# Max pass of a causal attention: diagonal pieces of four heads side by side in one PSUM bank, small pieces of several heads sharing a bank

**Profile.** How to read it: one execution, slowest core, us unless ns; L and a number is a source line. 1 busy time by engine, 2 the same in 40 slices (tenths; PEclk the granted TensorE clock), 3 DMA queues, 4 the chain that set the end, 5 groups by cost and what they waited for, 6 DMA issues and landing times. The chain is left out here.

```text
span 2448.5 us, 41562 instructions
## 1 busy us (share of the span) xinstructions
PE 2145.0 (88%) x12805; PEld 1304.4 (53%) x12805; DVE 1512.9 (62%) x3217; ACT 1024.6 (42%) x1517; POOL 647.4 (26%) x959
## 2 busy tenths in 40 slices
PE   5699999999999999999999999859986998999890
PEld 4334453453444444444444444347865887888680
DVE  3577768768767767777777777163223544544463
ACT  1216636636636635645645546611112433433110
POOL 2103213113113113113212111115761101000676
PEclk9769999999999999999999999969998999999995
DMA  3515514514514514425424431144664333332786
GB/s 106 130 30 119 109 55 95 144 49 103 133 55 107 128 47 116 117 49 119 120 55 116 105 77 58 51 156 153 214 217 155 112 120 129 108 102 92 226 252 199
DMA packets 185408, 283.42 MB, mean 116 GB/s; under 512 B 22940, under 2 KB 152604, under 8 KB 178972
## 3 DMA queue, kind: packets, MB, share of 16 engines
q1 hardware_dynamic: 170876, 245.30, 36.3%
q0 software_dynamic: 14336, 35.67, 4.8%
HBM read 145.79 MB, written 135.00 MB: 115 GB/s over the span
## 5 line engine op out<-in xcount | busy, mean ns | idle before, releaser
L1007 DVE TENSOR_REDUCE mx<-sm 128x1 f32<-128x512 f32 (+3 forms) x1536 | 764.0, 549 | 134.6 <-PE sm L600 126.1
L817 ACT ACTIVATE prob<-st 128x1024 f32<-128x1024 f32 (+3 forms) x768 | 582.3, 811 | 369.3 <-PE st L645 368.9
L597 PE MATMUL sm<-ka,qa 96*128 96x512 bf16 (+3 forms) x1536 | 489.3, 347 | 44.5 <-DVE mx L1007 20.3
L894 POOL TENSOR_SCALAR_AFFINE_SELECT prob<-prob 128x256 f32<-128x256 f32 x512 | 207.8, 412 | 812.7 <-ACT prob L817 808.4
L645 PE MATMUL st<-qa,ka 99*128 99x512 bf16 (+3 forms) x1536 | 377.5, 335 | 30.9 <-ACT prob L817 12.5
L597 PEld LDWEIGHTS sm<-ka,qa 96*128 96x128 bf16 x1536 | 147.1, 99 | 420.7 <-DVE mx L1007 304.3
L660 PE MATMUL pv<-prob,v 128*32 128x512 f32 (+3 forms) x3072 | 332.6, 505 | 1.4 <-POOL prob L894 1.0
L600 PE MATMUL sm<-maskb,identb 128*128 128x128 bf16 x1024 | 235.8, 231 | 0.0
L645 PEld LDWEIGHTS st<-qa,ka 99*128 99x128 bf16 x1536 | 129.5, 100 | 138.2 <-ACT prob L817 38.2
L570 PE MATMUL st<-big,w_qk 128*128 128x512 f32 x384 | 170.0, 602 | 7.0 <-DVE big L974 6.5
L877 POOL TENSOR_TENSOR parts<-res,parts 128x512 bf16<-128x512 f32 x64 | 74.0, 1156 | 365.3 <-ACT parts L778 266.0
(11 more groups left out here) (198 smaller groups left out, 3191.3 us busy)
## 6 DMA issues: line engine op xcount, KB each, us to landing
qk_parts<-parts SPq DMA_DIRECT2D x64, 384.0 KB, 3.2
ka<-qk_parts SPq DMA_DIRECT2D x192, 128.0 KB, 7.4
queues<-zero SPq DMA_DIRECT2D x32, 640.0 KB, 3.7
xg<-queues SPq DMA_DIRECT2D x40, 512.0 KB, 4.1
expert_out<-eo SPq DMA_DIRECT2D x40, 512.0 KB, 2.9
qa<-qk_parts SPq DMA_DIRECT2D x32, 384.0 KB, 5.4
h_rows<-hx SPq DMA_DIRECT2D x8, 1024.0 KB, 4.4
qa<-qk_parts SPq DMA_DIRECT2D x32, 256.0 KB, 5.6
```

The source lines that it names most:

```text
L597: ins = pe.matmul(sm[:, max_bank(k), 0:w], qa[0:AUG, slot, hh, P * i:P * (i + 1)], ka[0:AUG, slot, hh, k0:k0 + w], start=True, stop=not diag)
L817: a(prob[:, n % 4, :, off:BANK], st[:, 2 * p:2 * p + 2, off:BANK], ACT.Exp).then_inc(a_exp.sem, 1)
L894: nc.gpsimd.affine_select(out=at, in_=at, compare_op=ALU.is_ge, fill=0.0, base=0, pattern=[[0, 2], [1, P]], channel_multiplier=-1).then_in ...
L1007: nc.vector.tensor_reduce(mx[:, hh, kk:kk + 1], sm[:, max_bank(k), 0:w], AX.X, ALU.max, negate=True).then_inc(m_dve.sem, 1)
```

**Old kernel.**

| | before |
|---|---|
| time, median of 3 (lowest to highest) | 2446.29 us (2445.76 to 2446.78) |
| profiled execution: time, span | 2450.2 us, 2448.5 us |
| busy TensorE matmul (PE) | 2145.0 us, 88% of the span, 12805 instructions |
| busy VectorE (DVE) | 1512.9 us, 62%, 3217 instructions |
| busy ScalarE (ACT) | 1024.6 us, 42% |
| mean granted TensorE clock | 0.936 of full speed |

**Reference program.**

```python
scores = jnp.einsum('bhqd,bhkd->bhqk', q, k) * scale
causal = jnp.tril(jnp.ones((t, t), dtype=bool))
scores = jnp.where(causal[None, None], scores, -jnp.inf)
att = jax.nn.softmax(scores, axis=-1)
y = jnp.einsum('bhqk,bhkd->bhqd', att, v)
```

**Change tried.** The max pieces are cut anew. The diagonal 128x128 pieces of the four heads of one query tile lie side by side in one bank: the mask goes in first, as one matmul of 512 columns (the mask repeated four times), and four score matmuls of 128 columns add to it. What is left of each row below 512 columns goes without mask, several heads to a bank where they fit (4 x 128, 2 x 256, 1 x 384), and the whole 512-column pieces stay as they were. A reduction of VectorE gives one column per head of the bank. `mx` has three places per row, filled once with a large number where no piece writes, and one reduction replaces the copy and the minimum of `max_end`. A unit has 38 pieces instead of 48; their order changes, and a step takes 4, 3 or 2 of them instead of 4.

```diff
+EACH = [(hh,) for hh in range(UH)]
+SIDE = {w: [tuple(range(x, x + n)) for x in range(0, UH, n)] for w, n in ((P, 4), (2 * P, 2), (3 * P, 1))}
+DIAGS = [(SIDE[P][0], i, P * i, P, 0) for i in range(TILES)]
+WIDE = [(heads, i, 0, BANK, 1) for i in range(4, TILES) for heads in EACH]
+SMALL = [(heads, i, 0, P * i, 1) for i in range(1, 4) for heads in SIDE[P * i]]
+SMALL += [(heads, i, BANK, P * i - BANK, 2) for i in range(5, TILES) for heads in SIDE[P * i - BANK]]
+MAX_COUNT = [4, 3, 2, 2, 4, 4, 4, 4, 4, 3, 2, 2]
+MAX_FROM = [sum(MAX_COUNT[:s]) for s in range(NS + 1)]
+MAXES = MAX_FROM[NS]
+TURN_AT, TURN_STEP = MAX_FROM[1], 1
+diags, rest = iter(DIAGS), iter(SMALL + WIDE)
+MAX_ORDER = [next(diags) if n == 2 else next(rest) for n in MAX_COUNT for _ in range(n)]
...
             def max_block(u, slot, k):
-                hh, kk = MAX_ORDER[k]
-                i, k0, w = MAX_BLOCKS[kk]
+                heads, i, k0, w, part = MAX_ORDER[k]
...
-                diag = k0 + w == P * (i + 1)
-                ins = pe.matmul(sm[:, max_bank(k), 0:w], qa[0:AUG, slot, hh, P * i:P * (i + 1)], ka[0:AUG, slot, hh, k0:k0 + w],
-                                start=True, stop=not diag)
-                if diag:
-                    ins = pe.matmul(sm[:, max_bank(k), w - P:w], identb[:], maskb[:], start=False, stop=True)
+                if part == 0:
+                    pe.matmul(sm[:, max_bank(k), :], identb[:], maskb[:].unsqueeze(1).to_broadcast([P, UH, P]),
+                              start=True, stop=False)
+                for x, hh in enumerate(heads):
+                    ins = pe.matmul(sm[:, max_bank(k), w * x:w * (x + 1)], qa[0:AUG, slot, hh, P * i:P * (i + 1)],
+                                    ka[0:AUG, slot, hh, k0:k0 + w], start=part > 0, stop=part > 0 or x == len(heads) - 1)
                 ins.then_inc(m_pe.sem, 1)
...
-                    blocks = [k for k in range(MAX_PER * s, MAX_PER * (s + 1)) if left >= 2]
+                    blocks = [k for k in range(MAX_FROM[s], MAX_FROM[s + 1]) if left >= 2]
...
+            nc.vector.memset(mx[:], BIG).then_inc(const_made, 1)
...
-                nc.vector.tensor_reduce(mx[:, hh, kk:kk + 1], sm[:, max_bank(k), 0:w], AX.X, ALU.max, negate=True).then_inc(m_dve.sem, 1)
+                nc.vector.tensor_reduce(mx[:, heads[0]:heads[-1] + 1, i, part],
+                                        sm[:, max_bank(k), 0:w * len(heads)].rearrange("p (h k) -> p h k", k=w),
+                                        AX.X, ALU.max, negate=True).then_inc(m_dve.sem, 1)
...
-                nc.vector.tensor_copy(nmax[:, :, 0:x], mx[:, :, 0:x]).then_inc(t_dve.sem, 1)
-                tt(nmax[:, :, x:], mx[:, :, x:2 * x], mx[:, :, 2 * x:], ALU.min).then_inc(t_dve.sem, 1)
+                nc.vector.tensor_reduce(nmax[:], mx[:], AX.X, ALU.min).then_inc(t_dve.sem, 1)
```

More of the change, by code:

```diff
@@ L236, in _ @@
                     ins.then_inc(eff_made, 1)
[L242 to L250, removed]
+EACH = [(hh,) for hh in range(UH)]
[4 more added lines that the diff above has]
+SMALL += [(heads, i, BANK, P * i - BANK, 2) for i in range(5, TILES) for heads in SIDE[P * i - BANK]]
+ROW_PARTS = 3
+BIG = 3.0e38
 STEPS = [(c, j) for c in range(2) for j in range(4 * (c + 1))]
@@ L256 @@
 LAST_OF = {s: c for s, (c, j) in enumerate(STEPS) if j == 4 * (c + 1) - 1}
-TURN_AT = 4
+MAX_COUNT = [4, 3, 2, 2, 4, 4, 4, 4, 4, 3, 2, 2]
+assert len(MAX_COUNT) == NS
+MAX_FROM = [sum(MAX_COUNT[:s]) for s in range(NS + 1)]
[3 more added lines that the diff above has]
+MAX_ORDER = [next(diags) if n == 2 else next(rest) for n in MAX_COUNT for _ in range(n)]
+assert sorted(MAX_ORDER) == sorted(DIAGS + WIDE + SMALL)
 TURN_BANK = 1
 max_bank = lambda k: k % 3 if k < TURN_AT else (2, 0)[k % 2] if k < TURN_AT + 4 else (k - 7) % 3
-MAX_AFTER, held = [], {max_bank(k): k - MAXES for k in range(MAXES)}
+MAX_AFTER, held = [], {max_bank(k): k - MAXES for k in range(MAXES - 3, MAXES)}
 for k in range(MAXES):
@@ L267 @@
     held[max_bank(k)] = k
-assert MAX_AFTER[TURN_AT + 4] == "turn"
-MAX_PER = MAXES // NS
-assert MAX_PER * NS == MAXES and MAX_PER == 4
+assert TURN_AT == 4 and MAX_AFTER[TURN_AT + 4] == "turn"
 def alone(eng, sem, value, waited):
@@ L319, in towers @@
         prob = sb("prob", [P, 4, 2, BANK])
-        mx = sb("mx", [P, UH, len(MAX_BLOCKS)])
+        mx = sb("mx", [P, UH, TILES, ROW_PARTS])
         nmax = sb("nmax", [P, UH, TILES])
@@ L347, in towers @@
         t_pe = Steps(sem("turn_pe"), ["t"])
-        t_dve = Steps(sem("turn_dve"), ["cp", "mn", "hi", "res", "mid", "lo"])
+        t_dve = Steps(sem("turn_dve"), ["mn", "hi", "res", "mid", "lo"])
         m_stored, m_loaded = Moves(sem("m_stored")), Moves(sem("m_loaded"))
@@ L609, in maxima @@
                 pe.wait_ge(const_loaded, 16 * 5)
-                pe.wait_ge(const_made, 6)
+                pe.wait_ge(const_made, 7)
                 for u in range(2):
@@ L668, in attend @@
                 for s in range(NS):
-                    blocks = [k for k in range(MAX_PER * s, MAX_PER * (s + 1)) if left >= 2]
+                    blocks = [k for k in range(MAX_FROM[s], MAX_FROM[s + 1]) if left >= 2]
                     for p in range(2):
                         scores(s, p)
-                        if s * MAX_PER == TURN_AT and p == 0 and left:
+                        if s == TURN_STEP and p == 0 and left:
                             if left >= 2:
@@ L915, in _ @@
             nc.vector.tensor_copy(maskb[:], maskf[:]).then_inc(const_made, 1)
-            dve.wait_ge(const_made, 6)
+            dve.wait_ge(const_made, 7)
             def norm_stats(steps, run, src, tiles):
@@ L1003, in max_block @@
             def max_block(u, k):
-                hh, kk = MAX_ORDER[k]
-                w = MAX_BLOCKS[kk][2]
+                heads, i, _, w, part = MAX_ORDER[k]
                 dve.wait_ge(m_pe.sem, m_pe.by(f"m{k}", u))
-                nc.vector.tensor_reduce(mx[:, hh, kk:kk + 1], sm[:, max_bank(k), 0:w], AX.X, ALU.max, negate=True).then_inc(m_dve.sem, 1)
+                nc.vector.tensor_reduce(mx[:, heads[0]:heads[-1] + 1, i, part],
+                                        sm[:, max_bank(k), 0:w * len(heads)].rearrange("p (h k) -> p h k", k=w),
+                                        AX.X, ALU.max, negate=True).then_inc(m_dve.sem, 1)
             def max_end(u):
                 dve.wait_ge(m_dve.sem, m_dve.by(f"m{MAXES - 1}", u))
-                x = BANK // P
-                nc.vector.tensor_copy(nmax[:, :, 0:x], mx[:, :, 0:x]).then_inc(t_dve.sem, 1)
-                tt(nmax[:, :, x:], mx[:, :, x:2 * x], mx[:, :, 2 * x:], ALU.min).then_inc(t_dve.sem, 1)
+                nc.vector.tensor_reduce(nmax[:], mx[:], AX.X, ALU.min).then_inc(t_dve.sem, 1)
                 dve.wait_ge(t_dve.sem, t_dve.by("mn", u))
@@ L1065, in attend @@
                 for s in range(NS):
-                    if s * MAX_PER == TURN_AT and left:
+                    if s == TURN_STEP and left:
                         max_parts(u + 1)
-                    for k in range(MAX_PER * s, MAX_PER * (s + 1)):
+                    for k in range(MAX_FROM[s], MAX_FROM[s + 1]):
                         if left >= 2:
```

**Estimate beforehand.** The prediction took TensorE to set the pace in attention, VectorE close behind. About 3 us from the two lone max passes and 6 us from bank waits made 9 us: 2437 us, range 2424 to 2447 us.

**After the run.**

| | before | after |
|---|---|---|
| time, median of 7 (lowest to highest) | 2446.29 us (2439.07 to 2448.89) | 2434.03 us (2427.16 to 2436.76) |
| profiled execution: time, span | 2450.2 us, 2448.5 us | 2435.93 us, 2434.2 us |
| busy PE, DVE, ACT | 2145.0, 1512.9, 1024.6 us | 2122.0, 1493.2, 1036.9 us |
| instructions PE, DVE | 12805, 3217 | 12805, 2866 |

What follows compares the result with a forecast made beforehand.

Steps and rivals of the forecast that it cites:

- For TensorE the change is neutral: TensorE in each attention unit: still 80 matmuls and 22,528 columns, the same number of each width; only their order moves.
- Ten reductions a unit save 47 us of VectorE time: VectorE's max reductions: ten fewer a unit at 148 ns fixed cost, 1.5 us a unit, mostly off the path.
- The two lone max passes, which have no attention beside them, give 3 us: Max passes of the first two units, at granted clock 0.50 with VectorE nearly full: about 3 us saved.
- A third of TensorE's 20.3 us of waits for a bank will go, 6 us: TensorE's idle time ahead of the max matmuls, put down to VectorE: about a third of 20.3 us saved, 6 us.
- The strongest way to the other side: Steps with two diagonal banks: TensorE waits 0.3 us more in 30 units, 9 us, 2455 us; slower by over 0.2%: 0.11.

**Why the prediction was right, and where its reasons were not.**

The time, 2434.03 us, lies in the range of 2424 to 2447 us, and the direction held. The forecast gain was 9 us and the measured one 12 us, but that they are close is luck in good part: 6 of the 9 us were to come from a wait that grew, and the largest terms of the measured gain stand nowhere in the forecast. A unit below is the attention of four heads of one sequence, four units to a sequence; its max pass finds the highest score of each row ahead of it, in pieces that TensorE writes into PSUM banks and VectorE reduces. The program runs the sequences 1 to 5 in a loop; at its jump back the units 7, 11, 15 and 19 end and the units 8, 12, 16 and 20 begin.

- **"For TensorE the change is neutral": right.** The kernel has 12805 TensorE instructions before and after, and a unit at full clock takes 30.24 us before and 30.39 us after. The whole change is worth nothing where TensorE runs at full clock without a break: with the loop written out, so that the units 8, 12, 16 and 20 ran at a granted clock of 1.00 throughout, these four took 121.0 us in the kernel before and 121.6 us in the new one.
- **"Ten reductions a unit save 47 us of VectorE time": mis-sized, though the sum used it for the two lone max passes alone.** The fixed part was taken from durations (148 ns). The durations did fall by 44 us in sum, but VectorE's busy time in reductions fell only from 764.0 to 745.2 us, 59 ns for each of 320 reductions, since neighbouring reductions overlap in the records. The trace before could have shown it: back to back, the next reduction starts 198 ns after one of 128 columns and 598 ns after one of 512, which leaves a fixed part of 198 - (598 - 198)/3 = 65 ns. The Trainium skill ("Perfetto Trace Analysis", section "Optimizing Scalar/DVE Operations") says that the profiled latency of an instruction is about twice its engine-busy overhead, because half of it overlaps with the next one. The trace agrees in kind (148 ns by durations, 59 ns busy, a factor of 2.5); the 125 ns busy that the page gives for PSUM do not show in it.
- **"The two lone max passes, which have no attention beside them, give 3 us": right in size, half by its reason.** They went from 25.5 to 24.0 us and from 26.2 to 25.1 us, 2.6 us in all, and the first exponential came 2.3 us earlier. With the reductions put back head by head they took 24.9 and 25.5 us, so the ten reductions account for 1.3 us. Neither fewer reductions nor fewer banks are required for the rest: with the pieces of the kernel before reordered, each in its own bank with its own reduction, the passes took 24.0 and 24.6 us, and with the same pieces in shared banks 23.4 and 24.0 us.
- **"A third of TensorE's 20.3 us of waits for a bank will go, 6 us": wrong.** The row rose to 27.6 us, and it was 29.5 us in the fastest kernel with the loop (2423.48 us), so it is no measure of the time. In its place the traces show two other terms. The four first units behind the loop's jump fell from 133.9 to 127.6 us, and the seven last units of a sequence, with the projections behind them, from 531.1 to 525.0 us; a second pair of traces gave 132.1 to 127.1 and 530.2 to 524.7 us.
- **The strongest way to the other side (diagonal banks make TensorE wait, 9 us): it did not decide, but the diagonal banks are no help.** The old pieces with their own masks, sharing banks, took 2426.17 us: 8 us less than the change (0.9898 to 0.9929 of the kernel before, against 0.9930 to 0.9964).

**The main cause of the measured outcome** is that the ends and starts of sequences at the loop's jump got shorter. Of the 14.3 us between the two profiled spans, 6.3 us lie in the four units behind the jump and 3.6 us in the four that end behind it (324.1 to 320.5 us), and in a second pair of traces 5.0 and 3.2 of 10.5 us; the rest is spread over the start of the attention (2.3 us), the end of the loop (1.8 us) and smaller terms, of which 2.2 us are a router product with the same instructions at a higher granted clock, and the experts took 3.0 us back. Around the jump TensorE stood still twice, 1.65 and 1.83 us at one start before the change and 1.12 and 2.07 us after, and its clock then fell to half in four of four starts before and in three of four after. The four units behind the jump ran at half clock for 23.7 us before and 13.6 us after. Their time goes with this in the other kernels too: 123.5 us with 3.4 us at half clock (the old pieces in shared banks, a reduction for each head), 131.8 us with 23.8 us (the new kernel with the reductions put back). From the first exponential of the first unit to that of the last the time at half clock did not fall (75.1 us in both first traces, 64.9 and 68.3 us in the second ones); it moved away from these starts.

With the loop written out the kernel before took 2422.70 us and the new one 2417.36 us, so that 7 of the 12 us are gone by medians (the intervals, 0.9889 to 0.9928 and 0.9866 to 0.9917 of the looped kernel before, overlap, so what is left is not clear of noise). In the unrolled kernel before, the four units behind the jump took 121.0 us instead of 133.9 us and the four that end behind it 317.3 us instead of 324.1 us. Beside the waits at the jump the profile's instruction queues moved 4 or 5 packets of 8 or 16 KB at every such start of the two kernels, and none there with the loop written out.

What in the change shortens these starts is shown only in part. In the new cut the gain goes with the reductions: with those of the small pieces put back head by head, every matmul as in the new kernel, the time was 2445.65 us, 0.9992 (0.9982 to 1.0003) of the kernel before. But 3.8 us of that loss lie in units where the change had gained nothing, and the four units that end behind the jump kept their gain (320.4 us). In the old cut (the pieces of the kernel before, each diagonal with its own mask) it goes with order and banks: with matmuls, reductions and their order the same, the old pieces in shared banks took 2423.48 us and in banks of their own 2484.74 us, and merging the reductions there (2426.17 us) brought nothing. That pair shows what sharing is worth in that order, at full clock too (30.25 against 31.39 us for one unit); it does not show how sharing shortens the starts at the jump.

Open is why the ten reductions matter in the new cut and not in the old one. Put back in the new cut, nine of a unit's reductions stand in its first step, just ahead of the turn of the maxima (TensorE transposes them), and the starts behind the jump took 131.8 us instead of 127.6 us; that these two belong together was argued, not tried. Nor was the new cut tried with a bank for every piece. That the last units of a sequence gain more with the loop (6.1 us) than with the loop written out (523.7 to 521.5 us, 2.2 us) can be placed, but not explained: the four that end behind the jump gain 3.6 us with it and 1.2 us without, and the one at the loop's end 1.8 us and 0.3 us.

**What to carry to other kernels.**

Where one engine fills small banks and another empties them, count the handoffs: with three banks, sharing them between small pieces was worth 61 us in one order, while ten reductions a unit alone were worth nothing there. Read the fixed cost of an instruction from the distance of two that stand back to back, not from their durations. Before summing savings over a loop, compare its iterations: a unit behind the jump took 33.5 us and one outside the loop 30.2 us, and a change that moved nothing at full clock gained most of its 12 us at the jump. Try the loop written out first: it was worth 22 us to the kernel before, more than the change.

**What was not expected of the hardware.**

- Behind a jump back TensorE stood still for 0.9 to 2.1 us at each of the eight starts read (four before, four after the change), in a wait that the profile puts down to nothing six times ("issue") and to VectorE twice, with 4 or 5 transfers of the instruction queues around it, and often a fall of the granted clock to half behind it (means of 0.72 to 0.86 over 12 us). With the loop written out there were no such transfers there, and the clock stayed at 1.00 over these stretches.
- Records of neighbouring reductions overlap: 1536 of 549 ns (843 us) filled only 764.0 us.
- One reduction with four results of 128 columns takes 688 ns, one with one result of 512 columns 683 ns.
